# Moving the patch embedding from step 13 to step 9 of each group, and the pixel load into SP's loop

## The chip, the cores and the metric

One core of a Trainium2 chip runs the whole kernel. Times are microseconds on the device. The kernel before took 904.56 us, the median of three runs (904.45 to 905.69).

## The reference

The inputs are 32 images of 3 x 96 x 96 and 32 texts of 77 tokens of 256 numbers. All arithmetic is in float32.

```
patches: 36 per image, 16 x 16 x 3 = 768 numbers each
h = concat([cls, patches @ W.T + b]) + pos_enc ; h = concat([h, txt])      # 114 tokens x 256
xn = layernorm(h)
q, k, v = xn @ Wq, xn @ Wk, xn @ Wv                                        # 16 heads of 64
h = h + xn + (softmax(causal(q k^T / 8)) v) @ Wo
xn2 = layernorm(h)
gates = softmax(xn2 @ router_w + router_b); each token goes to its top 2 of 8 experts (capacity 570)
h = h + sum over its experts: gate * (gelu(xn2 @ w1 + b1) @ w2 + b2)
```

## The kernel before, in words

The 32 images are worked in G = 8 groups of GB = 4 images (4 x 114 = 456 token columns). Each group has 16 steps (`PAIRS`); a step handles the attention of two images for a pair of heads, four 114 x 114 score blocks. `steps()` yields N = 16 g + n, and every engine walks the same steps in its own program, in order. Engines meet through semaphores only. Matmuls are done in split precision (`halves`, lines 359 to 361): high times high, low times high, high times low.

In a step TensorE computes scores for steps n and n + 1 (even n only), weighs values for steps N - 5 and N - 4 (even n only), transposes the probabilities of step N - 3, and then does what else the step holds: a chunk of Q (even n) or K (odd n) two steps and more ahead (`chunk_at`), V, the output projection O of the group before (n = 4 and 5, only from group 1 on), the patch transposes E (n = 6), token transposes Y (n = 10) and logits L (n = 11) of the group before, and at n = 13, ahead of the step's other work, the token transposes X of the next group. In step 13 the K chunk is the first one of the next group, so it waits until X has been split into `xT_hi` (ScalarE, line 590) and `xT_lo` (VectorE, line 744). Steps 14 and 15 hold Q, K and the first V blocks of the next group.

Each such piece of work is a job. `step_jobs` lists them in order, and job i uses PSUM bank i mod 3: it can start when job i - 3 has been emptied. ScalarE and VectorE count what they have emptied in one semaphore each (`act_drained`, `dve_drained`), and `drained(name, k)` waits for the number of emptied jobs up to that one in the list.

The patch embedding M of a group: SP loads the pixels (`load_pixels`, line 377: twelve DMAs, then at line 385 two shifted copies within the on-chip tile, after waiting for the rows), ScalarE packs them (`pack`, line 612, step 4, last in its step), TensorE multiplies (`embed`, line 1083), VectorE empties the result to `embT` (`drain_embedded`, line 748). In iteration g this is done for group g + 2, in step 13. At step 6 of group g the patches of group g + 1 are transposed out of `embT` into `hraw`, which also takes the text (`load_text`, line 388).

SP's program is one ordered queue. It loads group 1's pixels and group 2's before the loop over the groups. In the loop it waits for `hx_done` (the tile `hraw` is free again, GpSimd, steps 1 and 2), loads the next text, then in group 0 clears the slots in DRAM (`clear_slots`, line 416, nine large DMAs), in the others loads pixels of group g + 2, and stores the results of group g - 1 (`set_out`).

After attention come the eight experts, which the change does not touch.

Of the kernel before, what the change touches and what calls it, by code (L numbers as in the profile page):

```python
# [45 lines left out]
G = B // GB  # L46
# [24 lines left out]
def build(nc, x, txt, tokW, tok_b, cls_token, pos_enc, Wq, Wk, Wv, Wo,  # L71
          router_w, router_b, w1, b1, w2, b2, out, slots):
    ctx = ExitStack()
    with ctx:
# [141 lines left out]
        packed = sem("packed")  # L216
# [22 lines left out]


        LAG_T, LAG_O = 3, 5
        AT_O, AT_V2, AT_E, AT_Y, AT_L, AT_X, AT_M = 4, 5, 6, 10, 11, 13, 13
        AT_PACK, AT_RSTD1, AT_RSTD2 = 4, 10, 8
        STATS2, MOMENTS2, NORM2 = {6: (0, 1), 7: (2, 3)}, 7, {9: (0, 1, 2, 3)}
        STATS1, MOMENTS1, NORM1 = {8: (0, 1), 9: (2, 3)}, 9, {11: (0, 1), 12: (2, 3)}
# [17 lines left out]
        def step_jobs(g, n):  # L263
            jobs = []
            if g < G:
                if n == AT_X and g + 1 < G:
                    jobs += [("X", KC * (g + 1) + k, "ad") for k in range(KC)]
                if n == AT_M and g + 2 < G:
                    jobs.append(("M", g + 2, "d"))
                if chunk_at(g, n):  # L270
                    jobs.append(chunk_at(g, n) + (("a", "d")[n % 2 == 0],))
                jobs += [("V", 2 * GB * f + 2 * b, "a") for f, b in value_jobs(g, n)]
                if n - AT_V2 in range(GB):
                    jobs.append(("V", 2 * GB * g + 2 * (n - AT_V2) + 1, "d"))
                if n == AT_E and g + 1 < G:
                    jobs += [("E", 2 * (g + 1) + i, "d") for i in range(2)]
                if n == AT_Y and g > 0:
                    jobs += [("Y", KC * (g - 1), "a"), ("Y", KC * (g - 1) + 1, "d")]
                if n == AT_L and g > 0:
                    jobs.append(("L", g - 1, "d"))  # L280
                if n - AT_O in range(2) and g > 0:
                    jobs.append(("O", 2 * (g - 1) + n - AT_O, "d"))
            if n == AT_C and g > 1:
                jobs.append(("C", g - 2, "d"))
            return jobs
# [84 lines left out]
        def _(sp):  # L370
# [16 lines left out]
            def load_text(g):  # L387
                sp.dma_start(hraw[CLS + 1:T, :, :], txt[bass.ts(g, GB)].rearrange("b t d -> t b d")).then_inc(text_in, 16)
# [27 lines left out]
                    sp.dma_start(slots[e * CAP:(e + 1) * CAP, :].rearrange("(t p) r -> p t r", p=T), fill[:, :, :]).then_inc(slots_cleared, 16)  # L416
                sp.dma_start(out[B * T:B * T + CAP, :].rearrange("(t p) r -> p t r", p=T), fill[:, :, 0:D]).then_inc(slots_cleared, 16)

            sp.wait_ge(packed, 2)
            load_pixels(2)  # L420
            for g in range(G):
                if g + 1 < G:
                    sp.wait_ge(hx_done, 2 * g + 2)
                    load_text(g + 1)
                if g == 0:
                    clear_slots()
                elif g + 2 < G:
                    sp.wait_ge(packed, g + 2)
                    load_pixels(g + 2)
                if g > 0:  # L430
                    wait_all(sp, drained("O", 2 * g - 1))
                    set_out(g - 1)
# [309 lines left out]
        def _(dve):  # L742
# [43 lines left out]
            def drain_embedded(g):  # L786
                drain("M", g, embT[:, :, :], job_bank("M", g)[:, 0:KC * GB * NP].rearrange("p (k t) -> p k t", k=KC))

            def drain_e(g, i):

                dve.wait_ge(filled, job_filled("E", 2 * g + i))
                dve.tensor_tensor(hraw[0:NP, 2 * i:2 * i + 2, :], job_bank("E", 2 * g + i)[0:NP, :].rearrange("p (k d) -> p k d", k=2),
                                  base[:, None, :].broadcast_to([NP, 2, D]), ALU.add).then_inc(dve_drained, 1)
# [139 lines left out]

            for N, g, n in steps():
                if g < G:
                    if n == AT_M + 1 and g + 2 < G:
                        drain_embedded(g + 2)
                    if n % 2 == 1 and chunk_at(g, n - 1):
                        drain_q(chunk_at(g, n - 1)[1])
                    if n - 1 - AT_V2 in range(GB):  # L940
                        drain_v(g, n - 1 - AT_V2)
                    if n == AT_E + 1 and g + 1 < G:
                        dve.wait_ge(hx_done, 2 * g + 2)
                        for i in range(2):
                            drain_e(g + 1, i)
                    if g > 0:
                        if n == AT_Y + 1:
                            drain_y(g - 1)
                        if n == AT_L + 1:
                            route(g - 1, 0)  # L950
                        if n - 1 - AT_O in range(2):
                            drain_o(g - 1, n - 1 - AT_O)
                    if n == AT_X and g + 1 < G:
                        drain_x(g + 1)
                if n == AT_C + 1 and g > 1:
                    route(g - 2, 5)
                if N < STEPS and N % 2 == 0:
                    mask_scores(N)
                if 1 <= N <= STEPS:

                    dve.wait_ge(exp_done, N)
                    dve.reciprocal(rc[:, (N - 1) % 4, :], rs[:, (N - 1) % 4, :]).then_inc(recip_done, 1)  # L962
                if N >= LAG_O:
                    give_low_outputs(N - LAG_O)
                if N < STEPS and N % 2 == 0:
                    mask_scores(N + 1)
                if 0 < g < G:
                    for b in STATS2.get(n, ()):
                        if b % 2 == 0:
                            dve.wait_ge(dve_drained, drained_by("O", 2 * (g - 1) + b // 2, "d"))  # L970
                        statistics(b, h2, st2, stats2)
                    if n == MOMENTS2:
                        moments(g - 1, st2, mv2, stats2, moments2)
                        vareps(g - 1, mv2, ve2, moments2, vareps2)
                    for b in NORM2.get(n, ()):
                        normalise_rows(g - 1, b)
                    if n in ROUTE_NOW and n != AT_L + 1:
                        route(g - 1, ROUTE_NOW[n])
                if g > 1 and n in ROUTE_NEXT and n != AT_C + 1:
                    route(g - 2, ROUTE_NEXT[n])  # L980
                if g + 1 < G:
                    if n == min(STATS1):
                        dve.wait_ge(text_in, 16 * (g + 2))
                        dve.wait_ge(dve_drained, drained_by("E", 2 * (g + 1) + 1, "d"))
                    for b in STATS1.get(n, ()):
                        statistics(b, hraw, st1, stats1)
                    if n == MOMENTS1:
                        moments(g + 1, st1, mv1, stats1, moments1)
                        vareps(g + 1, mv1, ve1, moments1, vareps1)
                    if n in NORM1:  # L990
                        dve.wait_ge(rstd1_done, g + 2)
                        dve.wait_ge(hx_done, 2 * g + 2)
                    for b in NORM1.get(n, ()):
                        normalise(b, xn[:, b, :], hraw[:, b, :], mv1, rstd1, xn_done)
# [76 lines left out]
        def _(pe):  # L1071
# [153 lines left out]
            for N, g, n in steps():  # L1225
                if n == AT_X and g + 1 < G:
                    transpose_tokens("X", g + 1, xn, xn_done)
                if n % 2 == 0:

                    for m in (N, N + 1):  # L1230
                        if m < STEPS:
                            scores(m)
                    for m in (N - LAG_O, N - LAG_O + 1):
                        if 0 <= m < STEPS:
                            weigh_values(m)
                if LAG_T <= N < STEPS + LAG_T:
                    transpose_probs(N - LAG_T)
                if g < G:
                    if n == AT_M and g + 2 < G:
                        embed(g + 2)  # L1240
                    if chunk_at(g, n):
                        project(*chunk_at(g, n))
                    for f, b in value_jobs(g, n):
                        project_v(f, b, 0)
                    if n - AT_V2 in range(GB):
                        project_v(g, n - AT_V2, 1)
                    if n == AT_E and g + 1 < G:
                        transpose_patches(g + 1)
                    if g > 0:
                        if n == AT_Y:  # L1250
                            transpose_tokens("Y", g - 1, rows[(g - 1) % 2], xn2_done)
                        if n == AT_L:
                            logits(g - 1)
                        if n - AT_O in range(2):
                            project_o(g - 1, n - AT_O)
                if n == AT_C and g > 1:
                    count_places(g - 2)
# [77 lines left out]
```

## Time and profile before

| | |
|---|---|
| median of three runs | 904.56 us |
| the profiled execution | 904.56 us, span 902.6 us |
| mean granted clock of TensorE | 0.966 |
| TensorE (PE) busy | 837.1 us, 93% |
| VectorE (DVE) busy | 559.4 us, 62% |
| ScalarE (ACT) busy | 508.1 us, 56% |
| GpSimd (POOL) busy | 374.4 us, 41% |

The span is the time from the first to the last instruction that the trace shows. Busy TensorE means that a matmul was under way; the matmuls overlap in its pipeline. A granted clock of 1.00 is 2.4 GHz, of 0.50 it is 1.2 GHz. In a timeline each line has start, duration, engine, source line, operation, and in brackets how long the engine had been idle and what released it.

### The profile page before, as it was taken

What the parts mean: (1) busy time and instruction counts of PE and PEld (TensorE: products, weight loads), DVE (VectorE), ACT (ScalarE), POOL (GpSimd) and SP (SyncE); (2) the same over time, 40 slices, a digit from 0 to 9 for tenths busy, and PEclk for the clock granted to TensorE, in tenths of its full rate; (3) what the DMA queues carried; (4) which work ended last, traced back from release to release, by engine and by line L of the source; (5) the groups of instructions that cost most, each with busy time, mean ns of one, the idle gap of its engine ahead of it and who ended that gap; (6) DMA issues with size and microseconds to landing.
All of it is one profiled execution on the core that took longest, in us unless ns stands there. A gap on an engine that the chain in (4) does not pass through costs nothing.

```text
span 902.6 us, 19862 instructions
## 1 busy us (share of the span) xinstructions
PE 837.1 (93%) x6897; PEld 755.2 (84%) x6897; DVE 559.4 (62%) x2433; ACT 508.1 (56%) x1686; POOL 374.4 (41%) x677
## 2 busy tenths in 40 slices
PE   4799999999999999999999999998249999999996
PEld 4688898888888889888888878978239999999996
DVE  3567438557665774855856677473337876668771
ACT  3477646656664674665666477372045655556551
POOL 2144324355543643725544465375212324431334
PEclk9799999999999999999999999997559999999999
DMA  8334120021012003102100100100345545544322
GB/s 242 89 96 132 64 66 12 1 65 41 18 35 64 24 1 87 33 2 63 40 10 19 36 18 2 31 11 5 115 117 161 139 97 145 124 113 115 69 28 27
DMA packets 61908, 57.64 MB, mean 64 GB/s; under 512 B 26783, under 2 KB 56651, under 8 KB 61696
## 3 DMA queue, kind: packets, MB, share of 16 engines
q1 hardware_dynamic: 41170, 45.15, 16.5%
q0 software_dynamic: 18944, 9.76, 6.7%
q10 hardware_dynamic: 1696, 1.49, 0.6%
q8 instruction: 55, 0.90, 0.4%
q14 instruction: 43, 0.35, 0.1%
HBM read 34.25 MB, written 21.89 MB: 62 GB/s over the span
## 4 chain that ended last, share of the span: by engine, by line
PE 79%; DVE 11%; issue 4%; ACT 2%; POOL 2%; DMA 2%; POOLq 0%; DVEq 0%
PE bank L359 14%; PE bank L360 13%; PE bank L361 13%; PE score_bank L1168 5%; PE o_bank L1189 5%; PE pT_bank L1177 5%; PE bank L1083 4%; DVE sm L928 2%; PE o_bank L359 2%; PE o_bank L360 2%; PE o_bank L361 2%; PE score_bank L359 2%; PE score_bank L360 2%; PE score_bank L361 2%; PE bank L1144 2%
## 5 line engine op out<-in xcount | busy, mean ns | idle before, releaser
L544 POOL TENSOR_SCALAR pr<-pr,rc 114x114 f32<-114x114 f32 x512 | 180.9, 370 | 294.5 <-DVE rc L962 293.5
L674 ACT ACTIVATE pr<-sm,nb 114x114 f32<-114x114 f32 x512 | 192.3, 383 | 7.7 <-DVE nb L932 7.6
L570 POOL DMA_INDIRECT out_dram<-yout,dest x40 | 74.0, 1850 | 163.4 <-ACT yout L718 161.9
L928 DVE CUSTOM_DVE_ANT_0 sm<-score_bank,mask 114x114 f32<-114x114 f32 x512 | 109.9, 272 | 50.9 <-PE score_bank L1168 50.9
L359 PE MATMUL bank<-xT_hi,wqkv_hi 128*128 128x456 f32 x256 | 105.1, 411 | 2.5 <-DVE qT L748 1.3
L668 ACT ACTIVATE pT<-pT_bank 114x456 f32<-114x456 f32 x128 | 70.6, 551 | 54.7 <-PE pT_bank L1177 54.7
L674 ACT ACTIVATION_READ_ACCUMULATOR pr<-sm,nb 114x1 f32 x512 | 99.2, 194 | 0.0
L360 PE MATMUL bank<-xT_lo,wqkv_hi 128*128 128x456 f32 x256 | 94.4, 369 | 0.0
L361 PE MATMUL bank<-xT_hi,wqkv_lo 128*128 128x456 f32 x256 | 94.3, 368 | 0.0
L526 POOL DMA_INDIRECT slots_dram<-rows,slot x64 | 75.8, 1185 | 35.3 <-DVE slot L907 19.0
L650 ACT ACTIVATE oT_hi<-o_bank 128x228 fp32r<-128x228 f32 x128 | 45.4, 355 | 77.5 <-PE o_bank L1189 67.6
L1177 PE MATMUL pT_bank<-ident,pr 114*114 114x114 f32 x512 | 75.2, 269 | 1.7 <-ACT pT L668 1.7
L359 PE MATMUL bank<-wo_hi,oT_hi 128*114 128x256 f32 x256 | 72.9, 285 | 0.0
L361 PE MATMUL bank<-wo_hi,oT_lo 128*114 128x256 f32 x256 | 72.8, 284 | 0.0
L360 PE MATMUL bank<-wo_lo,oT_hi 128*114 128x256 f32 x256 | 72.7, 284 | 0.0
L1168 PEld LDWEIGHTS score_bank<-kT,qT 64*114 64x114 f32 x1024 | 56.3, 176 | 18.7 <-issue 14.5
L744 DVE TENSOR_TENSOR oT_lo<-o_bank,oT_hi 128x228 fp32r<-128x228 f32 x128 | 47.5, 371 | 39.4 <-ACT oT_hi L650 39.1
L1189 PE MATMUL o_bank<-pT,vv 114*64 114x114 f32 x1024 | 67.1, 271 | 2.7 <-DVE oT_lo L744 2.2
L1168 PE MATMUL score_bank<-kT,qT 64*114 64x114 f32 x1024 | 67.7, 271 | 1.2 <-issue 0.6
L1177 PEld LDWEIGHTS pT_bank<-ident,pr 114*114 114x114 f32 x512 | 53.5, 136 | 15.5 <-issue 1.2
L744 DVE TENSOR_TENSOR hid_lo<-gl,hid_hi 128x282 fp32r<-128x282 f32 (+1 forms) x128 | 58.4, 456 | 4.4
L1189 PEld LDWEIGHTS o_bank<-pT,vv 114*64 114x64 f32 x1024 | 51.2, 138 | 11.4 <-issue 2.6
(198 smaller groups left out, 2214.4 us busy)
## 6 DMA issues: line engine op xcount, KB each, us to landing
stage_a<-in_L_ffn_w_dram SPq DMA_DIRECT2D x8, 1024.0 KB, 4.9
stage_b<-in_L_ffn_w_dram SPq DMA_DIRECT2D x8, 1024.0 KB, 7.1
slots_dram<-fill SPq DMA_DIRECT2D x8, 605.6 KB
xs<-slots_dram SPq DMA_DIRECT2D x8, 605.6 KB
pix<-in_x_dram SPq DMA_DIRECT2D x96, 36.0 KB, 2.2
hraw<-in_txt_dram SPq DMA_DIRECT2D x8, 308.0 KB
out_dram<-h SPq DMA_DIRECT2D x8, 308.0 KB
pix<-pix SPq DMA_DIRECT2D x7, 216.0 KB, 2.5
```

The costliest lines, as they stand in the source:

```text
L359: pe.matmul(out_ap, a[0], b[0], start=start, stop=False)
L360: pe.matmul(out_ap, a[0], b[1], start=False, stop=False)
L361: return pe.matmul(out_ap, a[1], b[0], start=False, stop=stop)
L526: pool.indirect_dma_start(slots, bass.IndirectOffsetOnAxis(ap=slot[:, j, b:b + 1], axis=0), rows[k % 2][:, b, :], None, bounds_check=E * C ...
L544: p = pool.tensor_scalar(pr[:, m % 4, i, :], pr[:, m % 4, i, :], rc[:, m % 4, i:i + 1], 1.0, ALU.mult, ALU.mult)
L570: pool.indirect_dma_start(out, bass.IndirectOffsetOnAxis(ap=dest[e % 2][:, t:t + 1], axis=0), yout[:, t, :], None, compute_op=ALU.add).the ...
L674: a = act.activation(pr[:, N % 4, i, :], sm[:, N % 2, i, :], ACT.Exp, bias=nb[:, N % 2, i:i + 1], scale=SCALE, accum_out=rs[:, N % 4, i:i ...
L744: dve.tensor_tensor(lo, whole, hi.bitcast(F32), ALU.subtract).then_inc(done, 1)
L928: m = dve.tensor_tensor_reduce(sm[:, N % 2, i, :], score_bank[i % 2][0:T, o:o + T], mask[:, :], 1.0, NEG, ALU.add, ALU.max, mx[:, N % 2, i ...
L1168: m = pe.matmul(score_bank[h][0:T, tokens], qT[head, c % 2, tokens], kT[head, c % 2, tokens], start=True, stop=True)
L1177: p = pe.transpose(pT_bank[0:T, i * T:(i + 1) * T], pr[:, m % 4, i, :], ident[0:T, 0:T])
L1189: p = pe.matmul(o_bank[m % 2][h * DK:(h + 1) * DK, b * T:(b + 1) * T], vv[:, b0 + b, v0:v0 + DK], pT[:, m % 2, 2 * b + h, :], start=True, ...
```

## The change

The embedding of group g + 2 moves from step 13 to step 9, where it is the last work of the step on TensorE; in the list of jobs it moves with it. VectorE empties it first in step 10, behind step 10's other drains in the text. VectorE's drain of X in step 13 moves ahead of its drain of the Q chunk of step 12. SP loads group 2's pixels in iteration 0 of its loop, after the text of group 1 and before the slots are cleared, instead of ahead of the loop.

```diff
--- before.py
+++ after.py
@@ -239,7 +239,7 @@
 
 
         LAG_T, LAG_O = 3, 5
-        AT_O, AT_V2, AT_E, AT_Y, AT_L, AT_X, AT_M = 4, 5, 6, 10, 11, 13, 13
+        AT_O, AT_V2, AT_E, AT_M, AT_Y, AT_L, AT_X = 4, 5, 6, 9, 10, 11, 13
         AT_PACK, AT_RSTD1, AT_RSTD2 = 4, 10, 8
         STATS2, MOMENTS2, NORM2 = {6: (0, 1), 7: (2, 3)}, 7, {9: (0, 1, 2, 3)}
         STATS1, MOMENTS1, NORM1 = {8: (0, 1), 9: (2, 3)}, 9, {11: (0, 1), 12: (2, 3)}
@@ -265,8 +265,6 @@
             if g < G:
                 if n == AT_X and g + 1 < G:
                     jobs += [("X", KC * (g + 1) + k, "ad") for k in range(KC)]
-                if n == AT_M and g + 2 < G:
-                    jobs.append(("M", g + 2, "d"))
                 if chunk_at(g, n):
                     jobs.append(chunk_at(g, n) + (("a", "d")[n % 2 == 0],))
                 jobs += [("V", 2 * GB * f + 2 * b, "a") for f, b in value_jobs(g, n)]
@@ -274,6 +272,8 @@
                     jobs.append(("V", 2 * GB * g + 2 * (n - AT_V2) + 1, "d"))
                 if n == AT_E and g + 1 < G:
                     jobs += [("E", 2 * (g + 1) + i, "d") for i in range(2)]
+                if n == AT_M and g + 2 < G:
+                    jobs.append(("M", g + 2, "d"))
                 if n == AT_Y and g > 0:
                     jobs += [("Y", KC * (g - 1), "a"), ("Y", KC * (g - 1) + 1, "d")]
                 if n == AT_L and g > 0:
@@ -416,17 +416,15 @@
                     sp.dma_start(slots[e * CAP:(e + 1) * CAP, :].rearrange("(t p) r -> p t r", p=T), fill[:, :, :]).then_inc(slots_cleared, 16)
                 sp.dma_start(out[B * T:B * T + CAP, :].rearrange("(t p) r -> p t r", p=T), fill[:, :, 0:D]).then_inc(slots_cleared, 16)
 
-            sp.wait_ge(packed, 2)
-            load_pixels(2)
             for g in range(G):
                 if g + 1 < G:
                     sp.wait_ge(hx_done, 2 * g + 2)
                     load_text(g + 1)
+                if g + 2 < G:
+                    sp.wait_ge(packed, g + 2)
+                    load_pixels(g + 2)
                 if g == 0:
                     clear_slots()
-                elif g + 2 < G:
-                    sp.wait_ge(packed, g + 2)
-                    load_pixels(g + 2)
                 if g > 0:
                     wait_all(sp, drained("O", 2 * g - 1))
                     set_out(g - 1)
@@ -933,8 +931,8 @@
 
             for N, g, n in steps():
                 if g < G:
-                    if n == AT_M + 1 and g + 2 < G:
-                        drain_embedded(g + 2)
+                    if n == AT_X and g + 1 < G:
+                        drain_x(g + 1)
                     if n % 2 == 1 and chunk_at(g, n - 1):
                         drain_q(chunk_at(g, n - 1)[1])
                     if n - 1 - AT_V2 in range(GB):
@@ -943,6 +941,8 @@
                         dve.wait_ge(hx_done, 2 * g + 2)
                         for i in range(2):
                             drain_e(g + 1, i)
+                    if n == AT_M + 1 and g + 2 < G:
+                        drain_embedded(g + 2)
                     if g > 0:
                         if n == AT_Y + 1:
                             drain_y(g - 1)
@@ -950,8 +950,6 @@
                             route(g - 1, 0)
                         if n - 1 - AT_O in range(2):
                             drain_o(g - 1, n - 1 - AT_O)
-                    if n == AT_X and g + 1 < G:
-                        drain_x(g + 1)
                 if n == AT_C + 1 and g > 1:
                     route(g - 2, 5)
                 if N < STEPS and N % 2 == 0:
@@ -1236,8 +1234,6 @@
                 if LAG_T <= N < STEPS + LAG_T:
                     transpose_probs(N - LAG_T)
                 if g < G:
-                    if n == AT_M and g + 2 < G:
-                        embed(g + 2)
                     if chunk_at(g, n):
                         project(*chunk_at(g, n))
                     for f, b in value_jobs(g, n):
@@ -1246,6 +1242,8 @@
                         project_v(g, n - AT_V2, 1)
                     if n == AT_E and g + 1 < G:
                         transpose_patches(g + 1)
+                    if n == AT_M and g + 2 < G:
+                        embed(g + 2)
                     if g > 0:
                         if n == AT_Y:
                             transpose_tokens("Y", g - 1, rows[(g - 1) % 2], xn2_done)
```

## Rows read from the trace of the kernel before

**Rows 1.** The page: its first line, and the chain by engine.

```profile
span 902.6 us, 19862 instructions
...
PE 79%; DVE 11%; issue 4%; ACT 2%; POOL 2%; DMA 2%; POOLq 0%; DVEq 0%
```

**Rows 2.** Busy time (and instructions) by stretch, group 3: PE, PEld, DVE, ACT, POOL, PEclk, DMA.

```profile
204.00:279.00 75.00, 74.25 (x637) 64.60 (x636) 48.19 (x253) 47.54 (x180) 36.86 (x76) 1.00 0.14 37
```

**Rows 3.** Waits: us in total, times, longest.

```profile
ACT tok L612 <- DMA pix<-pix: 42.5, 5, 9.2
...
PE bank L359 <- ACT xT_hi L590: 2.6, 2, 1.4
...
PE bank L359 <- DVE qT L748: 1.3, 6, 0.2
```

**Rows 4.** Timeline of TensorE, step 13 of group 5.

```profile
459.38 0.55 PE L1177 MATMUL pT_bank<-ident,pr 114*114 114x114 f32 x4
...
459.77 4.10 PE L1083 MATMUL bank<-tok,embW 96*128 96x144 f32 x32
...
463.61 0.47 PE L359 MATMUL bank<-xT_hi,wqkv_hi 128*128 128x456 f32 x1
```

**Rows 5.** Timeline of all engines, step 13 of group 6.

```profile
533.32 0.62 DVE L748 COPY qT<-bank 128x456 f32<-128x456 f32 x1
...
533.99 0.55 PE L1177 MATMUL pT_bank<-ident,pr 114*114 114x114 f32 x4
534.45 1.17 DVE L744 TENSOR_TENSOR xT_lo<-bank,xT_hi 128x456 fp32r<-128x456 f32 x2 [0.52 <-ACT xT_hi L590]
...
535.73 0.44 PE L359 MATMUL bank<-xT_hi,wqkv_hi 128*128 128x456 f32 x1 [1.18 <-ACT xT_hi L590]
```

**Rows 6.** Timeline of SP's DMA issues, groups 0 and 1.

```profile
55.53 0.32 SPq L388 DMA_DIRECT2D hraw<-in_txt_dram  x1
...
87.39 4.92 SPq L417 DMA_DIRECT2D out_dram<-fill  x1
...
113.69 0.30 SPq L388 DMA_DIRECT2D hraw<-in_txt_dram  x1
114.03 8.46 SPq L377 DMA_DIRECT2D pix<-in_x_dram  x12
122.53 2.08 SPq L385 DMA_DIRECT2D pix<-pix  x2
```

**Rows 7.** Timeline of ScalarE, step 4 of groups 0 and 1.

```profile
58.53 2.22 ACT L612 ACTIVATE tok<-pix 96x1152 f32<-96x1152 f32 x1
...
60.86 0.56 ACT L668 ACTIVATE pT<-pT_bank 114x456 f32<-114x456 f32 x1
...
126.94 2.22 ACT L612 ACTIVATE tok<-pix 96x1152 f32<-96x1152 f32 x1 [8.39 <-DMA pix<-pix]
```

**Rows 8.** Busy time by stretch, steps 4 and 5 of group 1, and the prologue.

```profile
118.50:129.30 10.80, 10.80 (x84) 10.34 (x83) 0.78 (x2) 2.41 (x3) 1.40 (x4) 1.00 0.27 70
...
24.70:25.00 0.30, 0.00 (x0) 0.00 (x0) 0.01 (x1) 0.00 (x0) 0.14 (x1) 0.56 0.73 81
```

**Rows 9.** Timeline of TensorE, step 6 of group 0.

```profile
61.73 1.00 PE L1189 MATMUL o_bank<-pT,vv 114*64 114x114 f32 x16
```

**Rows 10.** Timeline of TensorE in the prologue.

```profile
26.49 2.09 PE L1103 MATMUL bank<-ident,xn 114*128 114x114 f32 x8 [5.02 <-DVE xn L784]
30.00 0.74 PE L359 MATMUL bank<-wqkv_hi,xT_hi 128*114 128x512 f32 x1 [1.42 <-ACT xT_hi L590]
...
34.38 0.63 PE L360 MATMUL bank<-wqkv_lo,xT_hi 128*114 128x512 f32 x1
34.81 0.48 PE L361 MATMUL bank<-wqkv_hi,xT_lo 128*114 128x512 f32 x1
...
35.36 0.39 PE L360 MATMUL bank<-wqkv_lo,xT_hi 128*114 128x512 f32 x1
35.58 0.39 PE L361 MATMUL bank<-wqkv_hi,xT_lo 128*114 128x512 f32 x1
```

## The prediction

> **What bounds the kernel now.** I read the page's first line and its chain first: 902.6 us, with TensorE 79% of the chain that ended last [rows 1]. Then the stretches, one per group of images: in 75.00 us of the attention part TensorE is busy for 74.25 us at a granted clock of 1.00, VectorE and ScalarE for about 48 [rows 2]. So attention is TensorE's time, nothing removed from another engine shortens it, and anything that makes TensorE wait lengthens it by just as much. The view of waits agrees: of TensorE's waits inside attention there are few (1.3 us in six for `qT`, two for `xT_hi`, the longer 1.4 us), while ScalarE waits 42.5 us in five places for the pixels and nobody notices [rows 3]. The change adds no arithmetic and removes none. The question is which covers it takes away, and the timelines of the places touched say it. I write step n of group g, 16 steps a group.
>
> **Part 1: the embedding leaves step 13.** Its 32 matmuls (two halves of 8 positions, two records each) run from 459.77 to 463.61, 3.84 us [rows 4]; that time is the same in step 9, whose pixels ScalarE packs in step 4, so moving it is worth 0 by itself. But in step 13 it stands between the transposes of the next group's tokens (X) and the first projection of that group (K), which must wait until ScalarE has copied X and VectorE has subtracted its low half. Group 6 has no embedding there, and so is a measurement of what is left: the probabilities' transposes start at 533.99, the next work could start 0.39 later as it does at 459.38 and 459.77, so at 534.38, and K starts at 535.73, with 1.18 shown idle [rows 4, 5]. That is 1.35 us, and it will come in groups 0 to 5 as well.
>
> **Part 2: VectorE takes X before Q.** It looks like help for K, and is not. VectorE starts the low half at 534.45 because ScalarE's copy ends then, not because of the Q copy (533.32 plus 0.62) [rows 5]. X gets no earlier. But Q of step 12 now comes behind it, and K needs Q: the wait for X is a count of all VectorE drains up to X in the list of jobs, Q among them, and without the embedding K takes Q's bank (three jobs back) besides. The two low halves end at 534.45 + 1.17 = 535.62, the Q copy runs some 0.54 more (0.62 less the 0.08 by which records there overlap), and K follows 0.11 after, as now: 536.27. Against 534.38 that is 1.89 us in each of six groups, and 0.54 in group 6. Sum: 6 x 1.89 + 0.54 = **11.9 us**. From below, if Q doesn't count, 6 x 1.35 = 8.1; from above, with a full 0.63 and the reciprocal behind it (0.2), 6 x 2.2 + 0.8 = 14.
>
> **Part 3: SP loads group 2's pixels later.** Now they are issued ahead of the loop. After, they wait in the loop for group 0's `hx` and stand behind the text load, which goes out at 55.53; all other groups have that order already [rows 6]. In group 1 text went out at 113.69, then twelve issues of 8.46 us and the two shifted copies to 124.6, and ScalarE began to pack at 126.94: 13.25 us after the text [rows 6, 7]. In group 0 that gives 55.53 + 13.25 = 68.78; today the pack starts at 58.53 without a wait [rows 7], so it is late by 10.25 us. The five waits that come of this sequence now are 8.5 on average and 9.2 at most, this one 8.39, so they scatter by less than 1 us [rows 3, 7], and I put the bounds at 9.5 and 11.
>
> ScalarE is in order: behind the pack stand the copy of `oT_hi` (line 650), the copy of step 2's probabilities (60.86 to 61.42) and the exponentials of step 5 [rows 7]; VectorE waits for `oT_hi`, and TensorE for both. In groups 1 to 5 the same wait is hidden by the output projections, which stand only there, in steps 4 and 5: from 118.50 to 129.30 TensorE was busy for 10.80 of 10.80 us [rows 8]. Group 0 has none. Its TensorE is at the second weighing of values at 61.73 + 0.49 = 62.22 [rows 9] (16 records there, two weighings, the first half needs nothing new), and this one needs the copy: today ready 0.8 before. So TensorE stands from 62.2 to about 71.7, 10.25 - 0.8 = **9.4 us**.
>
> What is late next: after the stand come the rest of step 6 (Q, V, the patch transposes) and step 7, all TensorE's work, and over a whole group ScalarE needs 47.5 us for what holds TensorE for 74.3, VectorE 48.2 [rows 2]; they gain a third of each step and catch up. So I add nothing for a second wait, and at most 3 us, about the work of one such step on ScalarE (47.5 / 16).
>
> Then the clock. In the prologue TensorE stands for 5.02 us up to 26.49, and in the stretch from 24.70 the granted clock is 0.56, on its way from 2.4 to 1.2 GHz [rows 8, 10]. When steady work comes back at 30.00 it starts at the low level: matmuls 0.43 us apart (34.38, 34.81), and 0.22 apart (35.36, 35.58) once the clock is back [rows 10]. So about 4.9 us are run at half speed, 11.5 matmuls at 0.21 more each, 2.4 us. A stand of 9.4 us is longer than that one. Work in group 0 is more mixed, with small transposes, so I take **2.1 us**, between 0 and 2.5.
>
> The SP queue then clears the slots later by what the pixels take it, 114.03 to 122.53 + 2.08, so 10.6 us; the last of these DMAs ended at 87.39 + 4.92 = 92.31, and the next thing SP does is at 113.69, so 21.4 us cover it [rows 6]. The text of group 1 keeps its place. Nothing comes back for giving up the early load: the view of waits names no engine that waits for a transfer it could have been in the way of, so 0.
>
> **One rule of the Trainium skill weighed.** Twelve issues take 8.46 us here, 0.70 each, and that is most of the 13.25 [rows 6]. The Trainium skill, "DMA: Bandwidth & Descriptors", section "Issuing engines are not separate DMA queues", says that a sequencer's time to initiate a DMA is usually small beside the DMA itself; by that rule the pixels would be there soon after the text. The row decides against it here.
>
> **The sum.** 11.9 + 9.4 + 2.1 = 23.4 us on the profiled execution: 902.6 + 23.4 = 926.0 of span, and with the 1.96 us around it (904.56 less 902.6; that run is the median of the three) **928.0 us**.
>
> **Rivals.**
> - *The late pixels are hidden in group 0.* For: ScalarE's 42.5 us of such waits cost nothing today. Against: all five lie beside output projections. Only step 13 then pays: 904.56 + 11.9 = 916.5.
> - *Step 13 is covered, the late pixels are not.* For: the waits are short, and later slack could take them. Against: group 6 shows one at 1.18 idle, and rows 2 show no slack. 904.56 + 9.4 + 2.1 = 916.1.
> - *The load is quick once issued*, so that issue counts for one DMA and not twelve: 13.25 - 11 x 0.705 = 5.5 us, packing from 61.0, 2.5 late, TensorE stands 1.7 and keeps its clock. 904.56 + 11.9 + 1.7 = 918.2. Against: the issues are in one order on one queue, all groups alike. It is what the rule of the Trainium skill weighed above would make of this kernel.
> - *Faster.* VectorE's drain of X, put first, starts before the transposes are all done and its low half is ready when K comes; then group 6's 1.35 us goes too, and the embedding in step 9 lets VectorE catch up so that the six waits for `qT` at step 11 (1.3 us) go [rows 3]. 904.56 - 2.65 = 901.9. It decides from the point where the low halves end by 534.38; they start at 534.45, held by ScalarE, so this fails by 1.2 us, and Q of step 10, for which step 11 waits, stands behind the embedding too and is no earlier.
> - *The change doesn't do what it says* can only be so for the order on VectorE, which Part 2 takes in already.
>
> **Numbers.** Forecast 0.78; late pixels hidden 0.06; step 13 covered 0.05; quick load 0.04; faster 0.03; the remaining 0.04 is something slower still, a second stand behind the first, at 935 or more. Low end: 904.56 + 8.1 + 8.7 + 0 = 921.4 by the forecast's own bounds, and I take 918 to hold the quick load; high end: 14 + 10.2 + 2.5 + 3 = 29.7 gives 934.3. What this kernel's measurement can tell from no change is about 0.2%, 1.8 us. Faster by more 0.03, within it 0.02, slower 0.95.
>
> **What would show it.** In the profile after: (1) ScalarE's pack of group 2 waits about 10 us for the pixels, near 68.8, six such waits instead of five; (2) TensorE idle for some 9.4 us near 62.2 at the second weighing of values; (3) a granted clock near 0.5 for 4 to 6 us from about 65 to 76 in work; (4) seven waits of TensorE at K in step 13, six at about 1.7 shown idle and released by the `qT` copy rather than `xT_lo`; (5) the embedding in step 9 with no wait before it; (6) everything from the experts on shifted and of equal length. If (2) is missing, ScalarE's lateness had cover I don't see; if (4) shows 1.2, Q's place in the queue is harmless; if step 10 or 11 shows new waits, the embedding's new place costs too.

## The result, and the profile after

The changed kernel takes **930.78 us** (median; 928.31 to 930.97), beside 904.50 us for the kernel before (903.49 to 905.69) in the same comparison: a ratio of 1.0269, 95% interval 1.0249 to 1.0290. The prediction was 928.0, within 918.0 to 934.5. These medians are of four executions each. The record holds thirteen executions of the changed kernel, from 925.89 to 930.97 us with a median of 928.51, so the four of the comparison lie high among them, and the profiled one, at 927.24, lies low. The page's first line and the waits that answer to [rows 1] and [rows 3] (us in total, times, longest; line numbers have moved by two):

```profile
span 925.3 us, 19862 instructions
```

```profile
ACT tok L610 <- DMA pix<-pix: 51.0, 6, 9.3
...
PE bank L359 <- DVE qT L746: 12.3, 8, 1.7
```

ScalarE now waits for pixels six times and not five, and TensorE's wait for `qT` has grown from 1.3 us in six waits to 12.3 in eight; seven of the eight are the ones in step 13, 1.72 us each. The added wait of ScalarE is in group 0. First SP's queue, then ScalarE, then TensorE, as in [rows 6], [rows 7] and [rows 9]:

```profile
55.57 0.32 SPq L388 DMA_DIRECT2D hraw<-in_txt_dram  x1
55.93 7.72 SPq L377 DMA_DIRECT2D pix<-in_x_dram  x12
63.69 2.00 SPq L385 DMA_DIRECT2D pix<-pix  x2
...
67.93 2.14 ACT L610 ACTIVATE tok<-pix 96x1152 f32<-96x1152 f32 x1 [9.26 <-DMA pix<-pix]
...
70.88 1.03 PE L1187 MATMUL o_bank<-pT,vv 114*64 114x114 f32 x8 [8.48 <-ACT pT L666]
```

One late transfer is handed on here: the pack begins at 67.93 instead of 58.53, the probabilities' copy stands behind it, and TensorE stands for 8.48 us at the second weighing of values, which stood in one line of 16 records before and is cut in two of 8. The chain that ended last runs through the same place, with twelve issues on SP's queue ahead of these two lines, the last pixels and the copy behind them:

```profile
63.05 2.08 DMA pix<-in_x_dram
65.15 2.75 DMA pix<-pix
```

Step 13, here of group 3, TensorE and VectorE, answers to [rows 4] and [rows 5]:

```profile
329.33 0.55 PE L1175 MATMUL pT_bank<-ident,pr 114*114 114x114 f32 x4
329.79 1.17 DVE L742 TENSOR_TENSOR xT_lo<-bank,xT_hi 128x456 fp32r<-128x456 f32 x2 [1.06 <-ACT xT_hi L588]
...
330.88 0.62 DVE L746 COPY qT<-bank 128x456 f32<-128x456 f32 x1
...
331.60 0.45 PE L359 MATMUL bank<-xT_hi,wqkv_hi 128*128 128x456 f32 x1 [1.72 <-DVE qT L746]
...
332.52 0.58 PE L359 MATMUL bank<-xT_hi,wqkv_hi 128*128 128x456 f32 x1
332.90 0.58 PE L360 MATMUL bank<-xT_lo,wqkv_hi 128*128 128x456 f32 x1
333.28 0.58 PE L361 MATMUL bank<-xT_hi,wqkv_lo 128*128 128x456 f32 x1
```

K waits 1.72 us, and what releases it is the Q copy, not the low half of X. And then something that the prediction did not have: the matmuls that follow start 0.38 us apart, where in group 2 the same ones start 0.21 apart (256.25, 256.46, 256.67). The view of busy time by stretch, of the changed kernel, has the granted clock (the column after POOL) behind the stand in group 0 and behind step 13 of groups 2 to 6:

```profile
71.00:76.00 5.00, 5.00 (x21) 4.16 (x22) 3.39 (x22) 4.17 (x20) 1.39 (x4) 0.50 0.42 132
256.00:260.00 4.00, 4.00 (x46) 3.33 (x45) 1.87 (x16) 1.64 (x6) 1.68 (x6) 1.00 0.02 4
332.00:336.00 4.00, 4.00 (x31) 3.14 (x30) 0.30 (x3) 0.84 (x3) 1.06 (x4) 0.57 0.02 4
409.00:413.00 4.00, 3.82 (x43) 3.20 (x44) 1.68 (x14) 1.78 (x8) 1.41 (x5) 1.00 0.00 0
485.00:489.00 4.00, 3.76 (x22) 3.06 (x22) 0.50 (x3) 1.48 (x7) 1.39 (x4) 0.58 0.00 0
560.00:564.00 4.00, 4.00 (x45) 3.32 (x44) 2.04 (x18) 1.64 (x5) 1.68 (x6) 1.00 0.02 4
```

At 0.50 the engine runs at 1.2 GHz. It was there for the whole 5 us after the stand, and behind two of these five waits of equal length, not behind the other three.

**Step by step.** Every step has one transposition of probabilities on TensorE. The distance from its start to the next one's is the length of a step, read off the timelines. Where the two kernels differ (us; the label is the step in which the interval begins, all others agree within 0.1):

```
interval from            before    after      per group, after - before
group 0, steps 5 and 6    9.00     20.06      +11.06
step 9,  groups 0 to 5    3.67      7.59      + 3.92   the embedding comes
step 13, groups 0 to 5    7.58      5.60      - 1.98   the embedding goes, the wait comes
   of these, groups 3, 5            7.16      + 1.56   more, clock low
step 13, group 6          5.07      5.59      + 0.52
step 11, groups 1 to 5    5.64      5.15      - 0.49
step 12, group 2          3.26      2.94      - 0.32
```

The sum is 11.06 + 6 x 1.94 + 2 x 1.56 + 0.52 - 5 x 0.49 - 0.32 = 23.6 us. From the first such transposition to the last it is 562.58 us before and 586.23 after, 23.65 more: nothing is left over. I call this stretch the attention stretch. It scatters less than the whole: the part ahead of it lasts 51.9 to 53.1 us in the twelve profiles of this case and the part behind it 286.5 to 288.3. The medians of the result are 26.3 us apart, and the median of the thirteen executions is 24.0 above 904.50, which is nearer to what the steps add up to.

### The profile page after: what moved, and what is told of

It is laid out like the page before. It is cut to its first block, busy times and chain, and to the rows that moved or that the text cites. A ratio compares the mean times of both kernels' runs of the same rounds, so it can differ in the third digit from the quotient of the medians.

```text
span 925.3 us, 19862 instructions
## 1 busy us (share of the span) xinstructions
PE 841.4 (91%) x6897; PEld 758.9 (82%) x6897; DVE 563.6 (61%) x2433; ACT 507.6 (55%) x1686; POOL 373.7 (40%) x677
## 4 chain that ended last, share of the span: by engine, by line
PE 79%; DVE 8%; issue 4%; ACT 3%; DMA 2%; POOL 2%; SPq 1%; POOLq 0%; DVEq 0%; ACTq 0%
PE bank L359 14%; PE bank L360 13%; PE bank L361 13%; PE o_bank L1187 5%; PE score_bank L1166 5%; PE pT_bank L1175 5%; PE bank L1081 4%; PE o_bank L359 2%; PE o_bank L360 2%; PE o_bank L361 2%; PE score_bank L359 2%; PE score_bank L360 2%; PE score_bank L361 2%; ACT pr L672 2%; PE bank L1142 1%
## 5 line engine op out<-in xcount | busy, mean ns | idle before, releaser
L359 PE MATMUL bank<-xT_hi,wqkv_hi 128*128 128x456 f32 x256 | 105.7, 413 | 12.3 <-DVE qT L746 12.3
L359 PEld LDWEIGHTS bank<-xT_hi,wqkv_hi 128*128 128x128 f32 x256 | 48.9, 191 | 16.6 <-issue 13.4
```

The costliest lines, as they stand in the source:

```text
L359: pe.matmul(out_ap, a[0], b[0], start=start, stop=False)
```

## The experiments

The kernel before was timed again beside each set: medians 904.95, 904.93 and 905.80 us. The changed kernel was not timed again with them, so a difference from it is taken from 930.78; from 928.51, the median of thirteen, each would be 2.3 us smaller. The attention stretches of the profiles are the surer comparison, and are given too. The first four undo or make one part alone.

**1. The load alone put back** (a_early), from the changed kernel:

```diff
+            sp.wait_ge(packed, 2)
+            load_pixels(2)
             for g in range(G):
...
-                if g + 2 < G:
-                    sp.wait_ge(packed, g + 2)
-                    load_pixels(g + 2)
                 if g == 0:
                     clear_slots()
+                elif g + 2 < G:
+                    sp.wait_ge(packed, g + 2)
+                    load_pixels(g + 2)
```

> The changed kernel with SP's load of group 2's pixels put back ahead of the loop; all else as changed. Theory (the late load makes TensorE stand in group 0 and the clock falls there): the stand of 8.48 us and the 2.6 us at the low clock behind it go, so 930.8 - 11.1 = about 919.7, and no wait near 62 us. Rival (the late load only uncovered a stall that would be there anyway, or delays later groups): less than 5 us come back, 926 or more.

920.19 us (917.10 to 921.72), 10.6 less than the changed kernel. In its profile the pack begins without a wait and group 0's steps 5 and 6 last 9.01 us again, 11.05 less. The attention stretch is 9.5 us shorter (576.72), as the clock fell behind one more step 13 than in the profile of the changed kernel. The theory holds.

**2. VectorE's order alone put back** (a_qfirst), from the changed kernel:

```diff
             for N, g, n in steps():
                 if g < G:
-                    if n == AT_X and g + 1 < G:
-                        drain_x(g + 1)
                     if n % 2 == 1 and chunk_at(g, n - 1):
                         drain_q(chunk_at(g, n - 1)[1])
...
+                    if n == AT_X and g + 1 < G:
+                        drain_x(g + 1)
                 if n == AT_C + 1 and g > 1:
```

> The changed kernel with VectorE's order of step 13 as before: the drain of Q ahead of X. Theory: the wait of TensorE before K in step 13 falls from 1.72 us to about 1.2 in all seven groups, 7 x 0.54 = 3.8 us, and shorter stands may keep the clock up more often, so 923 to 927. Rival (the order is harmless, the wait is set by X alone): the waits stay at 1.72 and the time at 930.

922.31 us (921.22 to 923.02), 8.5 less by the medians, a little more than the 3.8 to 7.8 expected; the attention stretch is 6.0 us shorter (580.21). The waits, from its own view:

```profile
PE bank L359 <- ACT xT_hi L588: 8.5, 7, 1.4
```

Of these seven the longest is the prologue's (compare the 1.42 us at 30.00 in [rows 10]), and six are step 13's, now released by X, 1.18 us each. The seventh step 13, of group 1, waits 1.44 us and has no releaser that the trace shows. Step 13 lasts 5.07 to 5.09 us (5.34 in group 1), nowhere 7. So VectorE's new order costs 6 x 0.53 + 0.26 = 3.4 us by itself. The 3.1 us of the two falls of the clock went with it: behind the waits of 1.18 us and the one of 1.44 it fell in none of seven groups here, nor in any of the same seven in experiment 4. (Group 0's steps 5 and 6 were 0.55 us longer here than in the changed kernel, so 3.4 + 3.1 less 0.55 is the 6.0 of the stretch.)

**3. The load alone made late** (b_late), from the kernel before: the opposite edit of experiment 1.

```diff
-            sp.wait_ge(packed, 2)
-            load_pixels(2)
             for g in range(G):
...
+                if g + 2 < G:
+                    sp.wait_ge(packed, g + 2)
+                    load_pixels(g + 2)
                 if g == 0:
                     clear_slots()
-                elif g + 2 < G:
-                    sp.wait_ge(packed, g + 2)
-                    load_pixels(g + 2)
```

> The kernel before with only SP's load of group 2's pixels moved into the loop. Theory: the same stand of about 8.5 us and 2.6 us of low clock as in the changed kernel, 904.5 + 11.1 = 915.6. Rival (the stand needs the other edits too): 904 to 908.

915.75 us (914.78 to 916.35), a ratio of 1.0127 (1.0095 to 1.0158), 10.8 us. The wait is the same one:

```profile
71.77 1.03 PE L1187 MATMUL o_bank<-pT,vv 114*64 114x114 f32 x8 [8.67 <-ACT pT L666]
```

**4. The embedding alone moved** (b_m9), from the kernel before: the changed kernel with the edits of experiments 1 and 2 together.

```diff
-        AT_O, AT_V2, AT_E, AT_Y, AT_L, AT_X, AT_M = 4, 5, 6, 10, 11, 13, 13
+        AT_O, AT_V2, AT_E, AT_M, AT_Y, AT_L, AT_X = 4, 5, 6, 9, 10, 11, 13
...
+                    if n == AT_M + 1 and g + 2 < G:
+                        drain_embedded(g + 2)
                     if g > 0:
                         if n == AT_Y + 1:
```

> The kernel before with only the embedding moved from step 13 to step 9 (VectorE takes Q before X, pixels loaded early). Theory: six new waits at K in step 13 of 1.2 us idle, 1.4 us each in the step's length, 8.4 us; less 0.49 us in step 11 of five groups and 0.3 in group 2, 2.8 us; so 904.5 + 5.6 = 910, plus up to 3 us if the clock falls behind some of the waits. Rival (the embedding as cover is not needed, Q's place alone makes the waits): 902 to 904.

911.69 us (909.00 to 912.36), a ratio of 1.0077 (1.0054 to 1.0100), 6.7 us. Step 13 lasts 5.07 us in six of seven groups, step 11 5.15. By steps: 6 x (3.92 - 2.51) - 5 x 0.49 - 0.32 + 0.27 (group 1) = 6.0; the attention stretch has 569.15 - 562.58 = 6.57. The 0.6 us between them lie in the last two steps of the stretch, which came out 0.5 us longer in experiment 3 too, where no embedding is moved.

The parts add up. By the attention stretches they are 6.57 (embedding, experiment 4) + 6.02 (order on top of it, experiment 2) + 10.93 (load, experiment 3) = 23.5 us, and the whole change has 23.65. By the medians they are 6.7 + 8.5 + 10.8 = 26.0 beside 26.3, where the 8.5 already leans on 930.78. The order alone, with the embedding left in step 13, was not tried: the embedding would take the bank of Q with nothing to keep it from starting before Q is copied out, since X's drains would already have brought VectorE's count that far.

**5. Is it the clock?** Two fillings, in which TensorE multiplies for nothing while it would wait. In the late-load kernel (b_late_busy):

```diff
                     for m in (N - LAG_O, N - LAG_O + 1):
+                        if m == 2:
+                            spare = claim(*chunk_at(0, 6))[:, 0:GT]
+                            for _ in range(36):
+                                pe.matmul(spare, wqkv_hi[:, 0, 0:128], xT_hi[:, 0, :], start=True, stop=True)
                         if 0 <= m < STEPS:
                             weigh_values(m)
```

> The kernel before with the late load alone (915.8 us), and in group 0, in front of the second weighing of values where TensorE stands for some 8.7 us, 36 matmuls of 456 columns into a bank that is overwritten afterwards (36 x 0.21 = 7.6 us). They are not part of the computation. Theory (part of the price is the clock that falls during the stand): the granted clock stays at 1.00, the 1.7 to 2.5 us behind the stand go, 913.2 to 914. Rival (what follows the stand is ScalarE's backlog): no change, 915.8. If the filling is longer than the stand: slower than 915.8.

915.52 us (914.02 to 916.60): by the time, no difference from 915.75, so this run did not decide. Its steps say more: from the start of the second weighing to the end of step 6 (the next step's transposition) it takes 4.48 us with the filling and 6.02 without, and its attention stretch is 572.12 against 573.51, 1.4 us shorter. In the changed kernel (a_fill13):

```diff
                 if LAG_T <= N < STEPS + LAG_T:
                     transpose_probs(N - LAG_T)
+                if n == AT_X and g + 1 < G:
+                    pe.wait_ge(max_done, N + 1)
+                    for _ in range(7):
+                        pe.matmul(score_bank[0][:, 0:GT], wqkv_hi[:, 0, 0:128], wqkv_hi[:, 0, 512:512 + GT], start=True, stop=True)
                 if g < G:
```

> The changed kernel with seven matmuls of 456 columns (1.5 us) in step 13 of every group, between the probabilities' transposes and K, where TensorE waits for 1.72 us; they write a score bank that is free and are not part of the computation. Theory (in two or three groups of a run the clock falls behind that wait and K and the scores run at half speed, 1.57 us each): all seven steps last 5.60 us, the clock stays at 1.00, and the time falls from 930.8 by 3 to 5 us, to 926 to 928, although nothing is removed. Rival (the 1.57 us are a late partner, not the clock): steps of 7.16 us remain, 930.8.

926.15 us (922.00 to 927.47), with 49 matmuls more than the changed kernel: 4.6 less than 930.78, 2.4 less than 928.51, and 2.9 less in the attention stretch (583.36). All seven steps 13 last 5.60 to 5.63 us, and the stretches in which the clock had been low are now (view of stretches):

```profile
332.00:336.00 4.00, 4.00 (x45) 3.33 (x44) 1.72 (x16) 1.62 (x6) 1.67 (x6) 1.00 0.01 4
484.00:488.00 4.00, 4.00 (x44) 3.33 (x44) 1.69 (x15) 1.64 (x7) 1.69 (x6) 1.00 0.00 0
```

K starts no earlier than without the filling; only the clock is different. To decide on group 0, both fillings together (a_fill_both) and the seven alone once more (a_fill13_again), on one chip, in more rounds:

> The changed kernel with both fillings, none of them part of the computation: 36 matmuls in group 0's stand, where the late pixels hold TensorE, and seven in each step 13. Theory (clock): it keeps 1.00 through attention, so that against the kernel with the seven alone another 1.5 to 2.5 us go. Rival (what follows the stand is backlog): no difference between the two.

> The changed kernel with the seven matmuls in step 13 alone, beside the one with both on the same chip. Theory: 1.5 to 2.5 us slower than with both. Rival: the same.

922.19 us (921.39 to 925.92) with both, 925.76 (925.12 to 926.85) with the seven alone: 3.6 us by the medians. Steps 5 and 6 of group 0 last 18.06 us with both and 20.45 with the seven alone, 2.4 less. Of this 1.9 lies behind the start of the second weighing (4.50 us to the end of step 6 against 6.38), and the other 0.5 is a stand that was longer by that much. The stretch behind the stand, with both and then with the seven alone:

```profile
72.00:76.00 4.00, 4.00 (x27) 3.32 (x26) 3.43 (x21) 3.46 (x16) 1.39 (x4) 1.00 0.43 137
```

```profile
72.00:76.00 4.00, 4.00 (x18) 3.34 (x16) 2.56 (x21) 3.82 (x18) 1.39 (x4) 0.54 0.41 132
```

27 matmul records in the same 4 us in which there were 18, and TensorE busy throughout in both. So what follows the stand is the clock, not ScalarE's backlog. The medians give 1.2 us more than the steps do, which lies within the scatter of the parts outside attention.

**6. What makes the pixels late** (a_fewer), from the changed kernel:

```diff
-                        sp.dma_start(pix[2 * PX * c:2 * PX * (c + 1):2, b, :, :], src).then_inc(rows_in[b // 2] if g else first_in, 16)
+                        if g == 2 and c > 0:
+                            continue
+                        sp.dma_start(pix[2 * PX * c:2 * PX * (c + 1):2, b, :, :], src).then_inc(rows_in[b // 2] if g else first_in, 48 if g == 2 else 16)
```

> The changed kernel with only 4 of group 2's 12 pixel DMAs (the first of three channels); the other channels keep group 1's pixels, so group 2's embedding is not the reference's. Theory (the delay is the twelve issues in a row on SP's queue, 0.65 us each): the pack starts at 67.9 - 8 x 0.65 = 62.7, TensorE stands 3.3 us instead of 8.48, and the time falls by 5.2 us, to 925.6, or by up to 7.8 if the clock stays up. Rival (the delay is the transfer's latency and the two copies, the rule of the Trainium skill on issue time): the pack starts within 1 us of 67.9, 930.

The timelines of SP, ScalarE and TensorE:

```profile
56.16 0.32 SPq L390 DMA_DIRECT2D hraw<-in_txt_dram  x1
56.52 2.61 SPq L379 DMA_DIRECT2D pix<-in_x_dram  x4
59.96 1.93 SPq L387 DMA_DIRECT2D pix<-pix  x2
...
64.11 2.14 ACT L612 ACTIVATE tok<-pix 96x1152 f32<-96x1152 f32 x1 [4.86 <-DMA pix<-pix]
...
67.07 1.03 PE L1189 MATMUL o_bank<-pT,vv 114*64 114x114 f32 x8 [4.10 <-ACT pT L668]
```

From text to pack it takes 7.95 us instead of 12.36. Eight issues less are 5.1 us (7.72 - 2.61), of which 0.8 come back as SP's wait for the rows ahead of the copies, which the longer row of issues had hidden. From the end of the copies' issue to the pack it is 2.2 us in both. So the issues on SP's queue were most of the delay. The eight DMAs also carried two thirds of the pixels, but the chain of the changed kernel above shows what a transfer adds there: the last pixels land 2.08 us behind their issue's start. The time itself, 928.19 us (921.70 to 929.28), is 2.6 below 930.78 and not the 5.2 expected. Group 0's two steps are 16.14 us against 20.06, 3.9 less, for TensorE stood 4.10 us and not 3.3, and the clock fell behind the 4.10 us just as behind 8.48. In the profiled execution step 13 lasted over 7 us in four groups instead of two, which takes 3.1 back.

**7. A version that keeps both** (n_split), from the kernel before: the embedding as two jobs, M in step 9 (the first 128 output columns) and N in step 13 (the other 128), loads and VectorE's order as before.

```diff
+        AT_O, AT_V2, AT_E, AT_M, AT_Y, AT_L, AT_X, AT_N = 4, 5, 6, 9, 10, 11, 13, 13
...
+                if n == AT_N and g + 2 < G:
+                    jobs.append(("N", g + 2, "d"))
...
+                if n == AT_M and g + 2 < G:
+                    jobs.append(("M", g + 2, "d"))
...
+            def drain_embedded(g, k):
+                drain("MN"[k], g, embT[:, k, :], job_bank("MN"[k], g)[:, 0:GB * NP])
...
+                    for j in range(HPX):
+                        m = pe.matmul(dst[:, 0:GB * NP], embW[:, j, k * 128:(k + 1) * 128], tok[:, j, :],
```

> A new version from the kernel before: the embedding in two jobs of 16 matmuls, one half of the output columns in step 9 and the other in step 13, loads and VectorE's order as before. Theory (1.9 us of the second half still cover the 1.35 us that X needs, and work in step 9 shortens step 11 by up to 0.49 us in five groups): no wait at K in groups 0 to 5, 904.9 - 2.5 = 902.4 at best. Rival (the gain of step 11 needs the whole embedding in step 9, or the two more drains on VectorE eat it): 904 to 906.

**901.45 us** (898.82 to 904.13), a ratio to the kernel before of 0.9958 (0.9943 to 0.9973): 0.4% faster than the kernel before, and faster than the changed one. Step 13 in its timeline, group 3:

```profile
310.75 0.55 PE L1183 MATMUL pT_bank<-ident,pr 114*114 114x114 f32 x4
311.13 2.14 PE L1089 MATMUL bank<-tok,embW 96*128 96x144 f32 x16
313.01 0.46 PE L361 MATMUL bank<-xT_hi,wqkv_hi 128*128 128x456 f32 x1
```

No wait: the half of 1.9 us covers the 1.35 that X needs. Steps 9 and 13 last 5.63 and 5.62 us, together as long as 3.67 and 7.58, and step 11 lasts 5.15 in groups 1 to 5. The attention stretch is 2.64 us shorter (559.94) than in the kernel before, the median 3.5; the 0.9 between them is within the scatter outside attention.

## Why the prediction held, and where it missed

- **TensorE is the bound in attention**: right. Every microsecond that it was made to stand came out in the steps. (Of the two waits for `xT_hi` that the prediction counts inside attention, the longer is the prologue's, at 30.00 in [rows 10]; nothing in the sum rests on it.)
- **Part 1, the uncovered wait for X**: predicted 1.35 us each from group 6; experiment 4 has step 13 at 5.07, which is 7.58 less 3.92 and then 1.41 more (1.68 in group 1). Right.
- **Part 2, the order on VectorE makes it worse**: 1.89 per group predicted, 1.94 measured; 0.54 in group 6 predicted, 0.52 measured; the releaser is `qT`, as said.
- **The step that missed: the clock in step 13.** The sum gave it nothing. The granted clock fell behind two of seven waits in the profiled execution of the changed kernel, three of seven with the load put back, four of seven in experiment 6, at 1.56 us each. Group 6 of the kernel before had told me of a wait of 1.18 us with no fall, and I took the same for 1.72. That the number of falls is also why the changed kernel's executions lie apart is likely and not shown: only one of them has a profile, and the mean granted clock goes with the time in part only (0.961 at 925.89 us and 0.950 at 930.34, but 0.957 at both 927.50 and 930.86).
- **A second miss: step 11.** I had put the six short waits for `qT` there down as out of reach, and the gain of the embedding's new place at 0. They went in groups 1 to 5, 0.49 us each with what follows them, and 0.32 in group 2's step 12. In group 3 VectorE's copy of step 10's Q, before and then after, is this line:

```profile
301.74 0.62 DVE L748 COPY qT<-bank 128x456 f32<-128x456 f32 x1
```

```profile
320.65 0.63 DVE L746 COPY qT<-bank 128x456 f32<-128x456 f32 x1 [0.26 <-PE bank L361]
```

Step 10 starts at 299.15 before and at 318.75 after, so the copy comes 0.7 us earlier against TensorE's work, and VectorE now waits for TensorE there where it had been behind. That VectorE gains its lead while TensorE embeds is my reading; no run took it apart. The prediction's argument against this gain, that Q stands behind the embedding too, is true of the order; what it drew from it, that Q is no earlier, is not.

- **Part 3, the stand in group 0**: 9.4 predicted, 8.48 measured. The size was off because group 1's 13.25 us from text to pack was taken; here it was 12.36, twelve issues in 7.72 instead of 8.46. The mechanism is as said. In groups 1 to 5 the wait is covered, since their steps 5 last 10.71 us, as long as those of groups 6 and 7, which pack nothing; that it is the output projections that cover it is read from [rows 8], and no run took them away.
- **The clock behind it**: 2.1 predicted; 11.06 - 8.48 = 2.58 in the profile. From the start of the second weighing to the end of step 6 it takes 6.84 us beside 4.50 with the filling, so 2.3 by that reading, and 1.9 and 1.5 in the two pairs of experiment 5. The size was about right.
- **The rule on issue time** of the Trainium skill ("DMA: Bandwidth & Descriptors", section "Issuing engines are not separate DMA queues"): a sequencer's time to start a DMA is usually small beside the DMA. For one of these DMAs of 36 KB the issue is under a third, 0.64 us beside the 2.08 that the last one took to land; but twelve issues in a row are 7.72 us, and then they and not the transfer set the time. Experiment 6 shows it by taking eight away.
- **The sum**: 23.4 us predicted on the profiled execution, 22.7 found there (925.3 - 902.6). That they agree so well is partly luck. Two misses of opposite sign nearly cancel in the attention stretch, 3.1 for the clock and 2.8 for steps 11 and 12, and so do two smaller ones in group 0, 0.9 too much for the stand and 0.5 too little for the clock behind it; the part behind attention happened to be 1.0 us shorter than in the profile before. The medians of four give 26.3. What set the slower executions apart stays open, since none of them was profiled.

## What to carry to other kernels

Work that stands between a result and its consumer on the busiest engine is a cover: before it is moved, find a place in the same trace that lacks it (a last group, an edge) and read the wait there. A cover need only be as long as the wait, so split it and use the rest where it helps. An engine in order hands a late transfer on to everybody behind it: look at where the same wait is harmless now, and ask what hides it there and whether the new place has that too.

## What the runs showed of the hardware

A wait of TensorE of 1.72 us, behind transpositions of tokens (1.41 us) and of probabilities (0.55), was followed by a fall of the clock from 2.4 to 1.2 GHz in some places of one execution and not in others: in two of seven in the changed kernel, in three and four of seven in two others. Matmuls of 456 columns then started 0.38 us apart and not 0.21, and each fall cost 1.56 us. Behind twelve waits of 1.18 us and two of 1.44 in the same place, in two profiles, it did not fall. The length of one wait is not all, though. At the end of attention, in the kernel before, several short waits stand close together, none over 1.12 us, and the clock is low behind them too (0.50 granted from 612 to 615); 16 matmuls that take 1.00 us elsewhere take 1.81:

```profile
609.86 0.61 PE L1189 MATMUL o_bank<-pT,vv 114*64 114x114 f32 x8 [1.12 <-DVE oT_lo L744]
...
612.87 1.81 PE L1189 MATMUL o_bank<-pT,vv 114*64 114x114 f32 x16
```

Matmuls whose result nobody uses, put into the gaps of step 13, add work and remove no wait, and made the kernel 2.4 to 4.6 us faster. The low clock behind group 0's stand cost no less after 4.10 us than after a longer one: from the second weighing to the end of step 6 it takes 7.31 us there, 6.0 to 6.8 in the five profiles with a stand of 8.5 to 9.4 us, and 4.50 at full clock.
